# Whole silu on ScalarE for the large feed-forward tiles of a decoder layer

### What is the reference?

```python
x = x + attn_ref(layernorm(x))      # sigmoid(g)*tanh(v) fed to a scan h = a*h + x, a = 0.001 + 0.998*sigmoid(d)
x = x + xattn_ref(layernorm(x), ctx, ctx, mask, Wq, Wk, Wv)   # one head, softmax over 722
x = x + ffn_ref(layernorm(x))

def _bitlinear(x, w):
    return jnp.einsum('bsi,oi->bso', _act_quant(x), _weight_quant(w))
gate = jax.nn.silu(_bitlinear(x, w_gate))       # 512 -> 2048
up = _bitlinear(x, w_up)                        # 512 -> 2048
return _bitlinear(gate * up, w_down)            # 2048 -> 512
```

### What was edited?

ScalarE computes silu whole for f = 0, 1, 2 and 4 as well; before those tiles it runs silu once on a spare column and, after the batch's output is copied, exp on that column, so that the function table is changed there. VectorE multiplies silu by up and takes the maximum of each chunk behind it. Besides: VectorE takes the magnitude sum of one more chunk of the gate weights, and ScalarE's first one moves a step later; `add_scan(0)` goes ahead of `weight_scale(0)`; `softmax_max(1, 0)` goes ahead of the subtraction for `wx_lo`; the statistics of layer norm 3 are split so that `p_lo` and the minimum can stand in other places; VectorE takes one more part of the context rows of b = 5 from GpSimd; and TensorE takes `down_small` and `sum_groups` earlier in the pass behind the small tile.

```diff
-    ABS_AT = {0: [(0, 0)], 1: [(0, 1), (0, 3)], 2: [(1, 0), (1, 1)], 3: [(1, 2), (1, 3)]}
-    ABS_COUNT = [3, 7, 11]
+    ABS_AT = {1: [(0, 0), (0, 1)], 2: [(1, 0), (1, 1)], 3: [(1, 2), (1, 3)]}
+    ABS_COUNT = [2, 6, 10]
...
+        SILU = (0, 1, 2, SMALL + 1, NT - 2, NT - 1)
...
-        LAST_PART = (SMALL + 2, 2)
+        BY_VECTOR = [(SMALL + 2, 1), (SMALL + 2, 2)]
...
                 if f - 1 == SMALL:
+                    down_small(bank[4])
                     down(f - 2, bank[5], KI - 3, KI)
-                    down_small(bank[4])
+                    sum_groups(bank[3])
...
                     scores(b + 1, 0)
                     turn_q3(f, True)
-                    sum_groups(bank[3])
...
+            def table(function):
+
+                act.activation(spare[:, :], eps[:, :], function).then_inc(passed_a, 1)
+
             def silu_gate(f, c, par):
-
                 n = ROWS[f]
...
                 copy_x2(f)
                 cols_hi(b + 1, 1)
-                for c in range(1 if f == SMALL else NC):
-                    tanh_gate(f, c, f % 2)
+                if f in SILU:
+                    table(ACT.Silu)
+                    for c in range(NC):
+                        silu_gate(f, c, f % 2)
+                else:
+                    tanh_gate(f, 0, f % 2)
...
                 scale_y(b)
                 y_hi(b)
+                table(ACT.Exp)
                 if b < B - 2:
                     copy_hid(f, 0, bank[3])
                     softmax(b + 1)
...
             q_hi(4)
+            table(ACT.Silu)
             copy_x2(0)
             cols_hi(3, 1)
             scale_y(2)
-            tanh_gate(0, 0, 0, first=True)
+            silu_gate(0, 0, 0)
             y_hi(2)
             for c in range(1, NC):
-                tanh_gate(0, c, 0, first=True)
+                silu_gate(0, c, 0)
             cols_hi(4, 0)
+            table(ACT.Exp)
             softmax(3)
...
                 if j == 0:
+                    weight_abs(0, 2)
                     rows_lo(SMALL)
                     normalise(SMALL + 2)
                     rows_lo(SMALL + 1)
                     normalise(SMALL + 3)
-                    weight_abs(0, 2)
+                    weight_abs(0, 3)
...
                 if j == 2:
-                    weight_scale(0)
                     add_scan(0)
                 if 2 <= j < 2 * KD - 2:
                     add_scan(j - 1)
+                if j == 2:
+                    weight_scale(0)
...
-            def hidden(f, c, maxima=True):
+            def hidden_silu(f, c):
+
                 n = ROWS[f]
                 hc = hid[0:n, c * 512:(c + 1) * 512]
-                dve.wait_ge(t_ready, NC * f + c + 1)
-
-                dve.scalar_tensor_tensor(hc, tt[c % 2][0:n, :], 1.0, gu_bank(f, c)[0][0:n, :], ALU.add, ALU.mult).then_inc(pg_ready, 1)
-                if c > 1:
-                    hidden_max(f, c - 1)
                 dve.wait_ge(pg_ready, NC * f + c + 1)
                 dve.wait_ge(up_mm, NC * f + c + 1)
                 dve.tensor_tensor(hc, hc, gu_bank(f, c)[1][0:n, :], ALU.mult).then_inc(hid_ready, 1)
-                if maxima and c in (1, NC - 1):
-                    hidden_max(f, (0, NC - 1)[c > 1])
+                hidden_max(f, c)
...
-                ln3_stats(f, f % 2)
-                p_lo(b)
+                ln3_sum(f, f % 2)
+                ln3_bn(f)
+                if f - 1 == SMALL:
+
+                    p_lo(b)
+                    ln3_low(f)
+                    ln3_mean(f)
+                else:
+                    ln3_mean(f)
+                    p_lo(b)
+                    ln3_low(f)
                 ln3_quant(f, f % 2)
...
+            softmax_max(1, 0)
             dve.wait_ge(wx_hi_ready, 1)
             dve.tensor_tensor(wx_lo[:, :, :], wx_raw[:, :, :], as_f32(wx_hi[:, :, :]), ALU.subtract).then_inc(wx_ready, 1)
...
-            softmax_max(1, 0)
             y_lo(0, 0)
             softmax_max(1, 1)
```

More of the change, by code:

```diff
@@ L580, in rows_lo @@
                 for n in parts:
-                    if (b, n) == LAST_PART:
+                    if (b, n) in BY_VECTOR:
                         continue
@@ L719, in weight_total @@
                 pe.wait_ge(wabs, ABS_COUNT[m])
-                pe.wait_ge(wabs_v, 1)
+                pe.wait_ge(wabs_v, 2)
                 pe.matmul(wall[m], ones[:, :], wsum[:, m, :], start=True, stop=True).then_inc(wall_ready, 1)
@@ L826, in pv @@
                     r, j0, j1 = ROW_PARTS[n]
-                    if (b, n) == LAST_PART:
-                        pe.wait_ge(ctx_ready_v, 1)
+                    if (b, n) in BY_VECTOR:
+                        pe.wait_ge(ctx_ready_v, BY_VECTOR.index((b, n)) + 1)
                     elif b >= WHOLE_PV:
-                        pe.wait_ge(ctx_ready, 3 * (b - WHOLE_PV) + n + (0 if b > LAST_PART[0] else 1))
+                        pe.wait_ge(ctx_ready, 3 * (b - WHOLE_PV) + n + 1 - (len(BY_VECTOR) if b > SMALL + 2 else 0))
                     for j in range(j0, j1):
@@ L1367, in _ @@
             y_hi(b)
-            act.activation(spare[:, :], eps[:, :], ACT.Silu).then_inc(passed_a, 1)
+            table(ACT.Silu)
             for c in range(NC):
@@ L1610, in ln3_stats @@
                 ln3_sum(f, par)
-                ln3_mean(f, par)
+                ln3_bn(f)
+                ln3_mean(f)
+                ln3_low(f)
             def ln3_sum(f, par):
@@ L1618, in ln3_sum, with ln3_bn, ln3_mean, ln3_low @@
                                          op0=ALU.add, op1=ALU.max, accum_out=top[0:n, :]).then_inc(x2_ready, 1)
-            def ln3_mean(f, par):
-                n, n0 = P, LN3 * f
+            def ln3_bn(f):
                 dve.wait_ge(x2_ready, f + 1)
-                dve.bn_stats(stats[0:n, 0, :], x2_bank(f)[0:n, :]).then_inc(ln3_step, 1)
-                dve.wait_ge(ln3_step, n0 + 1)
+                dve.bn_stats(stats[0:P, 0, :], x2_bank(f)[0:P, :]).then_inc(ln3_step, 1)
+            def ln3_mean(f):
+                dve.wait_ge(ln3_step, LN3 * f + 1)
                 dve.sem_inc(passed, 1)
-                dve.bn_aggr(mv[0:n, 0, :], stats[0:n, 0, :]).then_inc(mv3_ready, 1)
+                dve.bn_aggr(mv[0:P, 0, :], stats[0:P, 0, :]).then_inc(mv3_ready, 1)
+            def ln3_low(f):
+                dve.tensor_reduce(low[0:P, :], x2_bank(f)[0:P, :], AX.X, ALU.min).then_inc(ln3_step, 1)
             def ln3_quant(f, par):
@@ L1635, in ln3_reach @@
                 n, n0 = P, LN3 * f
-                dve.tensor_reduce(low[0:n, :], x2_bank(f)[0:n, :], AX.X, ALU.min).then_inc(ln3_step, 1)
                 dve.wait_ge(mv3_ready, f + 1)
@@ L1659, in ln3_round @@
                 dve.wait_ge(ln3_step, n0 + 8)
-                if f >= NT - 2:
+                if f in SILU:
                     dve.tensor_scalar(sg[par][0:n, :], fac[0:n, :], winv[0:n, 0:1], None, ALU.mult).then_inc(sg_ready, 1)
@@ L1688, in hidden @@
                 dve.tensor_tensor(hc, hc, gu_bank(f, c)[1][0:n, :], ALU.mult).then_inc(hid_ready, 1)
-                if maxima and c in (1, NC - 1):
-                    hidden_max(f, (0, NC - 1)[c > 1])
+                hidden_max(f, c)
             def hidden_small(f):
                 n, hc = ROWS[f], hid[:, 0:512]
-                dve.wait_ge(t_ready, NC * f + NC)
+                dve.wait_ge(t_ready, NC)
                 dve.scalar_tensor_tensor(hc, tt[0][:, :], 1.0, gu_bank(f, 0)[0], ALU.add, ALU.mult).then_inc(pg_ready, NC)
@@ L1808, in hidden_all @@
                 for c in range(NC):
-                    hidden(f, c)
+                    hidden_silu(f, c)
             def both(b, f):
-                ln3_stats(f, f % 2)
-                p_lo(b)
+                ln3_sum(f, f % 2)
+                ln3_bn(f)
+                if f - 1 == SMALL:
[3 more added lines that the diff above has]
+                else:
+                    ln3_mean(f)
+                    p_lo(b)
+                    ln3_low(f)
                 ln3_quant(f, f % 2)
@@ L1824, in both @@
                 if f == SMALL:
[L1825 to L1828, removed]
+                    for _, n in BY_VECTOR:
+                        r, j0, j1 = ROW_PARTS[n]
+                        dve.wait_ge(ctx_hi_ready, 3 * (b - WHOLE_PV) + n + 1)
+                        dve.tensor_tensor(ctx_lo[b % 2][0:r, j0:j1, :], ctx_raw[b % 2][0:r, j0:j1, :], as_f32(ctx_hi[0:r, j0:j1, :]),
+                                          ALU.subtract).then_inc(ctx_ready_v, 1)
                     hidden_small(f)
@@ L1885, in _ @@
             y_lo(1, 1)
-            ln3_stats(0, 0)
+            ln3_sum(0, 0)
+            ln3_bn(0)
             p_lo(2)
+            ln3_low(0)
+            ln3_mean(0)
             softmax_inv(2)
@@ L1892, in _ @@
             softmax_max(3, 0)
-            hidden(0, 0)
+            hidden_silu(0, 0)
             y_lo(2, 0)
-            hidden(0, 1)
+            hidden_silu(0, 1)
             y_lo(2, 1)
             q_lo(4)
-            hidden(0, 2)
-            hidden(0, 3)
```

(2 more changed lines are left out.)

### Where does the old version spend its time?

One profiled execution on the slowest core, in us unless ns is written; L12 is line 12 of the kernel. 1 busy time (PEld: TensorE's weight loads), 2 busy tenths in 40 slices (PEclk: granted clock), 3 DMA queues, 4 the chain that ended last, 5 costly groups with the idle time before them and its releaser, 6 DMA issues.

```text
span 284.8 us, 4154 instructions
## 1 busy us (share of the span) xinstructions
PE 271.3 (95%) x1474; PEld 197.7 (69%) x1486; DVE 206.7 (73%) x475; ACT 155.3 (55%) x245; POOL 107.9 (38%) x76
## 2 busy tenths in 40 slices
PE   6999999999999999899998999999998899999996
PEld 6689998999997694447566558647766547655454
DVE  2768869998976795614699797788784798645673
ACT  1557299920685332338454844754765753744761
POOL 1106650003002000018724783495197491733610
PEclk9999999999999999999999999999999999999999
DMA  6999991059159981538553135451736310001002
GB/s 237 393 375 419 319 417 60 1 166 387 38 167 348 355 283 44 200 106 274 145 206 104 11 132 175 139 143 37 263 117 217 95 48 0 0 0 39 1 1 76
DMA packets 23411, 46.58 MB, mean 164 GB/s; under 512 B 1354, under 2 KB 9802, under 8 KB 22366
## 3 DMA queue, kind: packets, MB, share of 16 engines
q1 hardware_dynamic: 23390, 46.31, 47.7%
HBM read 44.66 MB, written 1.64 MB: 163 GB/s over the span
## 4 chain that ended last, share of the span: by engine, by line
PE 56%; DVE 18%; DMA 7%; POOL 5%; SPq 4%; ACT 4%; issue 4%; DVEq 0%
PE bank L890 12%; PE bank L634 8%; DMA raw<-in_w_gateT 7%; PE bank L636 7%; PE bank L635 7%; PE bank L833 4%; POOL ctx_lo L585 3%; PE bank L951 3%; PE psS L799 2%; PE psS L634 2%; PE psS L635 2%; PE psS L636 2%; DVE w_gate L1483 2%; DVE scanT L1442 1%; PE bank L939 1%
## 5 line engine op out<-in xcount | busy, mean ns | idle before, releaser
L576 POOL TENSOR_TENSOR ctxT_lo<-ctxT_raw,ctxT_hi 128x1448 fp32r<-128x1448 f32 (+1 forms) x10 | 33.1, 3316 | 46.0 <-ACT ctxT_hi L1163 46.0
L585 POOL TENSOR_TENSOR ctx_lo<-ctx_raw,ctx_hi 128x1536 fp32r<-128x1536 f32 (+2 forms) x17 | 41.8, 2484 | 12.0 <-ACT ctx_hi L1170 12.0
L890 PE MATMUL bank<-w_up,h3T 128*128 128x512 bf16 x86 | 22.6, 379 | 0.1
L634 PE MATMUL bank<-hT_hi,w_lo 128*128 128x384 f32 (+1 forms) x64 | 22.5, 352 | 0.0
L890 PE MATMUL bank<-w_gate,h3T 128*128 128x512 bf16 x84 | 22.1, 379 | 0.2
L636 PE MATMUL bank<-hT_hi,w_hi 128*128 128x384 f32 (+1 forms) x64 | 22.0, 343 | 0.0
L635 PE MATMUL bank<-hT_lo,w_hi 128*128 128x384 f32 (+1 forms) x64 | 21.9, 342 | 0.0
L561 POOL TENSOR_SCALAR veps<-mv 128x3 f32<-128x3 f32 (+1 forms) x4 | 2.1, 519 | 50.0 <-DVE mv L1393 50.0
L569 POOL TENSOR_TENSOR w_lo<-w_raw,w_hi 128x512 fp32r<-128x512 f32 x9 | 12.4, 1401 | 19.1 <-ACT w_hi L1103 19.1
L1218 ACT ACTIVATE tt<-bank,col 128x512 f32<-128x512 f32 x17 | 11.6, 685 | 12.8 <-PE bank L890 11.7
L951 PE MATMUL bank<-w_down,hidT 128*128 128x512 bf16 x74 | 17.4, 379 | 0.8 <-ACT hidT L1264 0.5
(11 more groups left out here) (239 smaller groups left out, 752.9 us busy)
## 6 DMA issues: line engine op xcount, KB each, us to landing
ctx_raw<-in_ctx_rows SPq DMA_DIRECT2D x7, 1280.0 KB
ctxT_raw<-in_ctx_cols SPq DMA_DIRECT2D x7, 724.0 KB, 4.7
ctxT_raw<-in_ctx_cols SPq DMA_DIRECT2D x7, 720.0 KB, 8.9
raw<-in_w_gateT SPq DMA_DIRECT2D x1, 4096.0 KB, 20.2
raw<-in_w_downT SPq DMA_DIRECT2D x1, 4096.0 KB, 14.8
w_down<-in_w_upT SPq DMA_DIRECT2D x2, 1024.0 KB, 20.4
raw_rest<-in_w_upT SPq DMA_DIRECT2D x2, 1024.0 KB, 24.5
x<-in_x SPq DMA_DIRECT2D x2, 768.0 KB, 8.1
```

The lines of the kernel that those rows point to most:

```text
L576: pool.tensor_tensor(ctxT_lo[:, :, t0:t1], ctxT_raw[:, :, t0:t1], as_f32(ctxT_hi[:, :, t0:t1]), ALU.subtract).then_inc(ctxT_ready[hf], 1)
L585: pool.tensor_tensor(ctx_lo[par][0:r, j0:j1, :], ctx_raw[par][0:r, j0:j1, :], as_f32(ctx_hi[0:r, j0:j1, :]), ALU.subtract).then_inc(ctx_re ...
L634: pe.matmul(dst, w_lo, x_hi, start=start, stop=False)
L890: mm = pe.matmul(gu_bank(f, c)[i][0:n, :], h3T[f % 2][:, k, 0:n], w[:, k, c * 512:(c + 1) * 512], start=(k == 0), stop=(k == KD - 1))
```

### How fast was the old version?

| | before |
|---|---|
| median of 3 runs | 286.76 us (286.75 to 287.42) |
| profiled execution, its own time | 286.76 us |
| its span | 284.8 us |
| TensorE matmuls busy | 271.3 us, 95% |
| VectorE busy | 206.7 us, 73% |
| ScalarE busy | 155.3 us, 55% |
| GpSimd busy | 107.9 us, 38% |
| granted TensorE clock | full in all 40 slices |
| chain that ended last | PE 56%, DVE 18%, DMA 7%, POOL 5% |

### What happened to the run time?

Change in run time: +0.41%.

The changed kernel takes 287.87 us (median of 6 runs, 287.60 to 288.16) and the kernel before 286.75 us (6 runs, 285.97 to 287.42). The ratio is 1.0041, its 95% interval 1.0028 to 1.0055: slower by 1.1 us. The prediction was 285.9 us.

The account below looks back on a forecast made before the run. The prediction took TensorE, busy 95% of the span at full clock, as the bound, so only its waits could be won. With 2.9 us saved and 2.0 added, 0.9 won gave 285.9 us, range 284.0 to 288.0.

Parts of the forecast that it names:

- The step that failed: GpSimd gives VectorE one subtraction ahead of the context columns: ends TensorE's 0.9 us wait, counted within 2.4 of 2.6 us saved.
- VectorE's freed time: In four large tiles VectorE loses an operation of about 0.7 us for each of four chunks; 0.5 us counted as saved.
- Silu and its table switches: ScalarE in four tiles: 1.5 us per switch, twice each, nearly 12 us, mostly hidden; 2.0 us added to the time.
- the first tile: The only place where TensorE runs ahead of VectorE, so that VectorE's dropped operations save time: 0.5 us.
- the last pass but one: The way back to exp puts off the softmax and its weights' copies ahead of TensorE's last attention: 0.9 us lost.
- the forecast 0.7: Third tile: the switch ahead of silu delays the first hidden product to near 189.7, so TensorE stalls 0.7 us.
- The new orders: Batch 1's row maxima and the first scan result's addition go earlier, ending TensorE waits of 1.0 and 0.7 us.
- The forecast's other terms: Everything but GpSimd's subtraction: earlier maxima and scan addition, VectorE's dropped operations (0.5 us saved), and the switches (2.0 us added).
- The other way out that was named: Each return to exp stands in full between output and softmax, four times 1.5 us, about 0.7 slack each: 288.3 us.

### Why was the prediction wrong?

The prediction was 285.9 us, 0.9 below the kernel before; the change took 287.87 us, 1.1 above it.

**The main cause of the slowdown is one subtraction moved from GpSimd to VectorE, the 128 x 1024 middle part of batch 5's context rows.** With it alone put back the kernel took 286.09 us, 0.9972 of the kernel before; with it alone added to the kernel before the time was 288.61 us, against 286.84. So it costs 1.8 us either way. Its own waits, read from the profile, come to nearly that: 1.77 + 0.43 + 0.35 us new, 0.9 gone.

**The step that failed.** The prediction counted this move as a gain of the 0.9 us for which TensorE had waited on GpSimd, and put nothing on VectorE's side, though it gives VectorE the operation. Measured, the term is 1.8 us lost. The gain was real: that wait is gone, and with the part back on GpSimd it is there again, 0.9 us. But the same pass of VectorE has to deliver the hidden values of the small tile, and TensorE, which was not waiting for them before, then waited 1.8 us for them, 0.4 us more for the low part of y behind them, and 0.3 us before that for the low part of the context rows itself.

**Why so much.** The added operation is 1.4 us long, and by itself it brings no stall for the hidden values, as the run with GpSimd made to wait shows. The rest comes from the 82 x 512 subtraction behind it, which VectorE had done before in 0.89 us: pushed later by 1.4 us, it fell behind the start of GpSimd's next operation (208.55 to 212.64 us) and took 3.79 us, to 213.2. Both engines' operations have two inputs in SBUF, the on-chip memory. When GpSimd was made to wait for VectorE, with no other edit, the same subtraction took 0.68 us, the stall for the hidden values went and the kernel took 286.49 us, 1.4 less. A wait added on one engine made the kernel faster, which added work as the cause can't explain. In that kernel the next pair collided the same way: a subtraction of 0.56 us took 3.36, ending half a microsecond behind GpSimd's 3.29 us operation, and TensorE waited 1.7 us. With that subtraction moved behind two others it took 0.56 us again and the kernel 285.66 us, 0.4 less than with the part on GpSimd, too little to be clear of noise. So without the collisions the move did no harm, but it did not clearly bring the forecast 0.9 us either. The Trainium skill says this in "SBUF — State Buffer", section "Who interferes with whom": a VectorE instruction with two SBUF inputs contends with a GpSimd instruction that reads SBUF, and whichever comes first holds the shared ports for the whole instruction. The traces agree: both long subtractions (3.79 and 3.36 us) end about 0.5 us behind the end of GpSimd's.

**VectorE's freed time was not free to use.** The prediction took four operations of 0.7 us off VectorE in each of four tiles. VectorE's busy time fell by 1.2 us in all. The operation moved in and the collision behind it account for 3.8 us: with the part back on GpSimd VectorE was busy 201.7 us. Even there tanh in place of silu made it 208.3, so the sixteen operations were worth 6.6 us and not 11. One reason is that they did not take 0.7 us each: in tile 2 of the kernel before, interleaved operations started as little as 0.60 us apart, and a maximum right behind its product, as in the new order, starts 0.72 us behind it. Another is the rounding of the hidden values, `hqi`, 128 x 2048. It comes earlier now and falls further into a GpSimd operation: in tile 2 it takes 3.20 us in place of 2.08, and 1.29 us where GpSimd is idle. VectorE in the changed kernel and GpSimd at the same time:

```profile
193.80 3.20 DVE L1797 TENSOR_SCALAR hqi<-hid,col 128x2048 int16<-128x2048 f32 x1
...
192.61 3.31 POOL L579 TENSOR_TENSOR ctxT_lo<-ctxT_raw,ctxT_hi 128x1448 fp32r<-128x1448 f32 x1 [1.96 <-ACT ctxT_hi L1166]
```

Its end, 197.0, is 1.1 us behind that of GpSimd (192.61 + 3.31 = 195.92), and so it was before (198.26 and 197.18). TensorE did not wait for it there.

**Silu and its table switches: right in mechanism and sign, priced somewhat too high.** The prediction had 2.0 us lost and 0.5 won, so 1.5 on balance. Measured, with the part on GpSimd in both: 286.09 us with silu and 285.09 with tanh, so 1.0 us (0.7 by the ratios to the kernel before). The profiles of the two, 1.3 us apart, show where, by the times at which TensorE starts the same transposes: silu won 0.6 us around the first tile (forecast 0.5) and lost 1.15 in tile 2 (0.7), 0.25 in tile 4 and 0.35 in the last pass but one (0.9). In tile 2 the switch stands between a late context copy and silu. The wait for the first product behind it was 0.74 us in the whole change and 0.97, 0.44 and 0.37 in three other profiles of kernels that are the same up to there; the copy waits for a DMA, so the agreement of 0.74 with the forecast 0.7 is partly luck. In the last pass but one the switch back to exp puts off the softmax and the copy of its weights, and TensorE waits 0.2 and 0.7 us; but the kernel with tanh has a wait of 0.76 us for the same copy, because in the new order VectorE takes layer norm 3's minimum (0.66 us) ahead of the subtraction that TensorE waits for. So most of the 0.7 us is that order's and not the switch's.

**The new orders: nearly right.** Row maxima ahead of the long subtraction, and the scan's addition ahead of three small operations, were to save about 1.5 us together (the other 0.9 of the 2.4 was GpSimd's). What is left of the change without the part and without silu took 285.09 us against 286.81, 1.7 us faster. 1.5 of it was there when TensorE turned the rounded input of the first feed-forward tile (138.29 us against 139.83). The 1.7 includes the orders of layer norm 3 and of the small tile's down product, about which the prediction said nothing, and no run separates them. Of the 1.0 us wait that the row maxima ended, 0.65 came back at once as a wait for the next softmax.

**The sum.** -1.7 for the orders, +1.0 for silu and +1.8 for the part are differences between successive kernels, so that they come to +1.1 shows nothing by itself; what bears it out is that the part cost 1.8 us alone, too. The forecast's other terms, without the part, say no gain at all (1.5 + 0.5 saved, 2.0 added), about 286.8 us; measured were 286.09. So they were 0.7 us too high, 0.5 of it in silu. That the 286.09 lies so near the 285.9 forecast for the whole change is luck.

**The other way out that was named.** 288.3 us, should each return to exp stand in full in front of its softmax, is near the 287.87 measured, but by luck: silu on ScalarE with all its switches cost 1.0 us, and the part cost 1.8. How it gets to 288.3 isn't said either: four times 0.8 us is 3.2, which with nothing saved gives 290.0.

**A trap on the way.** With tanh put back but the part still on VectorE the kernel took 288.57 us, which read as if silu were a gain. In that kernel TensorE's granted clock fell to one half behind the 1.8 us wait and cost 1.4 us, in five of six runs. With the part alone moved it fell in one run of four; in the whole change, with the same wait, in none of six, and with GpSimd made to wait, behind a wait of 1.7 us, in none of ten. What decides it no run here shows. The one run at full clock, 287.13 us, is 0.7 below the whole change and agrees with silu being a loss.

### What carries over to other kernels?

When work moves from GpSimd to VectorE or back, list what the other engine does at that moment: the three VectorE operations named above took longer by nearly what was left of GpSimd's operation, 1.9 to 3.1 us, up to five times their own length. A row whose duration varies (0.89 and 3.79 us for one shape) is to be laid beside the other engine's timeline before it is used as a price. And a move that ends one wait of TensorE is to be priced at the receiving engine as well: what does TensorE need from it next, and how late may it be? When a change has several parts, judge each in a kernel without the largest stall, for a stall can drag the clock with it, as the 1.8 us wait did in five of six runs.

### What did the runs show of the hardware that was not expected?

- A VectorE subtraction with two SBUF inputs waited for the end of a GpSimd subtraction that began before it: 82 x 512 took 0.68 us alone and 3.79 us behind one, 128 x 400 took 0.56 and 3.36 us. A conversion of 128 x 2048 from float32 to int16, SBUF to SBUF, with one large input, took 1.29 us alone and 3.2 us behind one.
- It went the other way as well: GpSimd's 128 x 1440 subtraction took 4.09 us where VectorE's 128 x 1024 was under way at its start, and 3.31 us where GpSimd had been made to wait for it.
- A change of function table cost ScalarE 1.28 us for the load and 0.20 for the dummy operation, 1.41 us from the end of one copy to the start of silu. The Trainium skill, "ScalarE: Activation LUTs", section "What ACT_TABLE_LOAD costs", gives the same 1.28 us for the load but about 2.66 us for a whole switch; in this trace the load starts within 0.02 us of the end of the operation before it, and no such further time is seen.
- Behind a TensorE wait of 1.8 us the granted clock fell to one half in one kernel, 0.4 us after the matmuls had begun again, and stayed there for some 3.4 us (0.68 and then 0.50 in stretches of 2 us, matmuls of 0.63 us in place of 0.40). In another kernel with the same wait it was 1.00.
